# Rows of the maxima sent part by part ahead of the seam's other transfers, the next x and its statistics moved into the MLP, the output product taken by tile

### Which function is being tuned?

```python
x: (4, 512, 288); c: (4, 288); FF = 1152; H, D = 16, 18
ada = silu(c) @ W_ada + b_ada
shift_msa, scale_msa, gate_msa, shift_mlp, scale_mlp, gate_mlp = split(ada, 6)
h = layernorm(x) * (1 + scale_msa) + shift_msa
q, k, v = split(h @ W_qkv + b_qkv)               # per head
attn = softmax(einsum('blhd,bmhd->bhlm', q * D ** -0.5, k))
x = x + gate_msa * (einsum('bhlm,bmhd->blhd', attn, v) @ W_proj + b_proj)
h = layernorm(x) * (1 + scale_mlp) + shift_mlp
x = x + gate_mlp * (gelu(h @ W_fc1 + b_fc1, tanh form) @ W_fc2 + b_fc2)
```

### Which lines change?

`mrow` sends each of the three parts as soon as it is there, in place of waiting for all three. The store of a batch's second half and the load of x1 are issued behind the rows of the next batch's second group; before, they were ahead of them. The x of batch b + 2 is loaded in the MLP of batch b, behind the rows of the first group of b + 1 and the store of the first half, and VectorE takes its statistics in steps FM + 4 to FM + 7 of that MLP, one tile a step; that of batch 1 is loaded at the start and its statistics are taken in units 6 and 7 of the first pass. The normalisation of the next x moves from unit (2, 0) to units (1, 6) and (1, 7), the addition that ends a batch from unit 3 to unit 6. `add_mlp` multiplies tile by tile, the first tile on a semaphore of its own (`f2t`). Two waits of GpSimd's program are reordered. Left out of the diff: the declarations of the semaphores `f2t` and `ydt`.

```diff
@@ -177,7 +177,7 @@
 
         EARLY = 4
         LATE = [(g, n) for g in (2, 3) for n in range(EARLY if g == 2 else 0, N1)]
-        LATE_IN_UNIT = [2, 1, 1, 2, 2, 2, 1, 1] + [2, 2, 2, 2, 1, 1, 2, 2] + [1, 1]
+        LATE_IN_UNIT = [2, 1, 1, 2, 2, 2, 1, 1] + [2, 2, 2, 2, 1, 2, 1, 1] + [2, 1]
         LATE_AT = [LATE[sum(LATE_IN_UNIT[:u]):sum(LATE_IN_UNIT[:u + 1])] for u in range(NG * U)]
         assert sum(LATE_IN_UNIT) == len(LATE)
 
@@ -223,11 +223,14 @@
 
         def mrow(sp, b, p):
 
-            sp.wait_ge(mstep, 3 * (NG * b + p + 1))
-            h0 = p % 2 * 2 * G
-            for q in range(HT):
-                t0 = (p // 2 * HT + q) * P
-                for j in range(3):
+            i, h0 = NG * b + p, p % 2 * 2 * G
+            for j in range(3):
+                if j == 0:
+                    sp.wait_ge(m0, i + 1)
+                else:
+                    sp.wait_ge(mstep, 3 * i + j + 1)
+                for q in range(HT):
+                    t0 = (p // 2 * HT + q) * P
                     sp.dma_start(QS[MROW + j:MROW + j + 1, h0:h0 + 2 * G, t0:t0 + P],
                                  mr[q * 2 * G:(q + 1) * 2 * G, p % 2, j, :]).then_inc(d_mrow[p % 2], 16)
 
@@ -283,28 +286,37 @@
                 sp.dma_start(QS[i * D:(i + 1) * D, hs, :], part(j, q0)).then_inc(d_stk[g], 16)
                 sp.dma_start(KS[i * D:(i + 1) * D, hs, :], part(k, k0)).then_inc(d_stk[g], 16)
 
+        def load_xs(sp, b):
+
+            sp.wait_ge(t1, 3 * b)
+            if b > 1:
+                sp.wait_ge(t2, 4 * (b - 1))
+            sp.wait_ge(v_init, 1)
+            sp.dma_start(xs[:, :, 0:C], x[b].rearrange("(t p) c -> p t c", p=P)).then_inc(d_x, 16)
+
+        def store(sp, b, q):
+            sp.wait_ge(yt, 2 * b + q + 1)
+            sp.wait_ge(v_init, 1)
+            sp.dma_start(out[b, q * 2 * P:(q + 1) * 2 * P, :].rearrange("(t p) c -> p t c", p=P),
+                         x1[:, 2 * q:2 * q + 2, :]).then_inc(d_out, 16)
+
         def body(sp, b, more):
             mrow(sp, b, 1)
-            if more:
-                sp.wait_ge(yd, 2 * b + 1)
-                sp.wait_ge(t1, 3 * b + 3)
-                sp.wait_ge(v_init, 1)
-                sp.dma_start(xs[:, :, 0:C], x[b + 1].rearrange("(t p) c -> p t c", p=P)).then_inc(d_x, 16)
+            if b > 0:
+                store(sp, b - 1, 1)
+                sp.wait_ge(d_out, 16 * 2 * b)
+                load_x1(sp, b)
             for g in (2, 3):
                 mrow(sp, b, g)
             if more:
                 front(sp, b + 1)
                 mrow(sp, b + 1, 0)
-            for i in range(2):
-                sp.wait_ge(yt, 2 * b + i + 1)
-                sp.wait_ge(v_init, 1)
-                sp.dma_start(out[b, i * 2 * P:(i + 1) * 2 * P, :].rearrange("(t p) c -> p t c", p=P),
-                             x1[:, 2 * i:2 * i + 2, :]).then_inc(d_out, 16)
+            store(sp, b, 0)
+            if b + 2 < B:
+                load_xs(sp, b + 2)
             if more:
+                sp.wait_ge(yd, 2 * b + 4)
                 load_gate(sp, b + 1)
-                sp.wait_ge(d_out, 16 * 2 * (b + 1))
-                sp.wait_ge(v_init, 1)
-                load_x1(sp, b + 1)
 
         @block.sync
         def _(sp):
@@ -355,9 +367,11 @@
             load_gate(sp, 0)
             mrow(sp, 0, 0)
             load_x1(sp, 0)
+            load_xs(sp, 1)
             for b in range(B - 1):
                 body(sp, b, True)
             body(sp, B - 1, False)
+            store(sp, B - 1, 1)
             sp.wait_ge(d_out, 16 * 2 * B)
 
 
@@ -689,6 +703,8 @@
                               start=(m == 0 and j == 0), stop=(m == FM - 1 and j == 2))
             if t == 1:
                 i.then_inc(f2, 1)
+            elif m == FM - 1:
+                i.then_inc(f2t, 1)
 
         @block.tensor
         def _(pe):
@@ -940,17 +956,23 @@
             nc.vector.wait_ge(ln2s, TT * b + HT * (q + 1))
             aggregate_tiles(ln2a, 10 * b + 5 * q, ln2v, tiles_of(q))
 
-        def normed(b, w, src, ready, done, ts, count):
+        def normed_tiles(b, w, src, ready, done, ts, count):
 
             nc.vector.wait_ge(ready, count)
-            n = ts.stop - ts.start
             for t in range(ts.start, ts.stop):
                 nc.vector.tensor_scalar(xs[:, t, 0:C], src[:, t, 0:C], mean[:, t:t + 1], rs[:, w, t:t + 1],
                                         ALU.subtract, ALU.mult).then_inc(done, 1)
+
+        def repeat_rest(b, w, done, ts):
+
+            n = ts.stop - ts.start
             nc.vector.wait_ge(done, TT * b + ts.stop)
-
             nc.vector.tensor_copy(xs[:, ts, C:3 * P].rearrange("p t (a c) -> p t a c", c=REM),
                                   xs[:, ts, KC * P:C].unsqueeze(2).to_broadcast([P, n, 3, REM])).then_inc(xnr[w], 1)
+
+        def normed(b, w, src, ready, done, ts, count):
+            normed_tiles(b, w, src, ready, done, ts, count)
+            repeat_rest(b, w, done, ts)
 
         def split_h(b, c):
             dve = nc.vector
@@ -1067,15 +1089,19 @@
         def add_mlp(b, q):
 
             dve = nc.vector
-            dve.wait_ge(f2, STEPS * b + FM * (q + 1))
             if 2 * b + q > 0:
                 dve.wait_ge(yt, 2 * b + q)
-            dve.tensor_tensor(tmp[:, :, :], BB[q][:, :, 0:C], gate[:, 1, :].unsqueeze(1).to_broadcast([P, HT, C]),
-                              ALU.mult).then_inc(yd, 1)
+            for t in range(HT):
+                if t == 0:
+                    dve.wait_ge(f2t, 2 * b + q + 1)
+                else:
+                    dve.wait_ge(f2, STEPS * b + FM * (q + 1))
+                dve.tensor_tensor(tmp[:, t, :], BB[q][:, t, 0:C], gate[:, 1, :], ALU.mult).then_inc((ydt, yd)[t], 1)
 
         def add_scaled(b, q):
 
             dve = nc.vector
+            dve.wait_ge(ydt, 2 * b + q + 1)
             dve.wait_ge(yd, 2 * b + q + 3)
             dve.wait_ge(g_x2, 2 * b + q + 1)
             dve.tensor_tensor(x1[:, tiles_of(q), :], x1[:, tiles_of(q), :], tmp[:, :, :], ALU.add).then_inc(yt, 1)
@@ -1093,16 +1119,18 @@
                 for u in range(U):
                     for h, n in LATE_AT[p * U + u]:
                         maximum(b, h, n, late_bank(h, n))
-                    if b > 0 and (p, u) == (0, 3):
+                    if b > 0 and (p, u) == (0, 6):
                         add_scaled(b - 1, 1)
+                    if b == 0 and (p, u) in ((0, 6), (0, 7)):
+                        dve.wait_ge(d_x, 16 * 2)
+                        for t in range(u % 2 * HT, u % 2 * HT + HT):
+                            stats(1, t, xs, ln1s)
+                    if b == 0 and (p, u) == (1, 2):
+                        aggregate_first(1)
+                    if more and (p, u) in ((1, 6), (1, 7)):
+                        normed_tiles(b + 1, 0, xs, g_rs1, xn1, tiles_of(u % 2), b + 2)
                     if more and (p, u) == (2, 0):
-                        normed(b + 1, 0, xs, g_rs1, xn1, slice(0, TT), b + 2)
-                    if more and (p, u) == (1, 4):
-                        dve.wait_ge(d_x, 16 * (b + 2))
-                        for t in range(TT):
-                            stats(b + 1, t, xs, ln1s)
-                    if more and (p, u) == (1, 5):
-                        aggregate_first(b + 1)
+                        repeat_rest(b + 1, 0, xn1, slice(0, TT))
                     if more and (p, u) == (2, 3):
                         split_h(b + 1, 0)
                         dve.wait_ge(t1, 3 * b + 5)
@@ -1156,7 +1184,12 @@
                     add_mlp(b, 0)
                 if k == FM + 3:
                     add_scaled(b, 0)
+                if b + 2 < B and FM + 4 <= k < FM + 4 + TT:
+                    dve.wait_ge(d_x, 16 * (b + 3))
+                    stats(b + 2, k - FM - 4, xs, ln1s)
             add_mlp(b, 1)
+            if b + 2 < B:
+                aggregate_first(b + 2)
             if not more:
                 add_scaled(b, 1)
 
@@ -1303,15 +1336,15 @@
             gp = nc.gpsimd
             max_rest(b, 1)
             gp.wait_ge(d_gate, 16 * (b + 1))
-            if isinstance(b, int) is False or b == 0:
+            if b == 0:
                 gp.wait_ge(v_bp, 1)
             gp.tensor_tensor(gb[:, :, :], gate[:, :, :], biasB[:, 0:2, :], ALU.mult).then_inc(g_gb, 1)
+            if more:
+                inverse_std(0, ln1v, b + 2, g_rs1, slice(0, TT))
+            max_rest(b, 2)
             gp.wait_ge(g_gb, b + 1)
             gp.wait_ge(d_x1, 16 * (b + 1))
             gp.tensor_tensor(x1[:, :, :], x1[:, :, :], gb[:, 0, :].unsqueeze(1).to_broadcast([P, TT, C]), ALU.add).then_inc(g_x1, 1)
-            max_rest(b, 2)
-            if more:
-                inverse_std(0, ln1v, b + 2, g_rs1, slice(0, TT))
             max_rest(b, 3)
             if more:
                 low_h(b + 1)
```

(8 more changed lines are left out.)

### Where does the old version spend its time?

One profiled execution on the slowest core, in us unless ns is written; L12 is line 12 of the kernel. 1 busy time (PEld: TensorE's weight loads), 2 busy tenths in 40 slices (PEclk: granted clock), 3 DMA queues, 4 the chain that ended last, 5 costly groups with the idle time before them and its releaser, 6 DMA issues.

```text
span 485.3 us, 8976 instructions
## 1 busy us (share of the span) xinstructions
PE 430.5 (89%) x3365; PEld 305.4 (63%) x3365; DVE 333.6 (69%) x647; ACT 258.3 (53%) x426; POOL 137.6 (28%) x163
## 2 busy tenths in 40 slices
PE   1986488889999997899999997999999997987996
PEld 0455014456699883466699873467799863555996
DVE  3896687776578876775678875866688884545631
ACT  1121015777745355687745365696744365776553
POOL 1456012222311623231311614132302524001143
PEclk9997657999999999899999998999999998999999
DMA  8975640101356004101554005002553012000000
GB/s 236 245 241 168 154 116 13 51 1 34 100 159 152 1 27 110 40 2 34 140 147 122 2 27 147 2 2 65 155 144 80 3 57 67 3 3 1 1 24 26
DMA packets 35904, 37.66 MB, mean 78 GB/s; under 512 B 4602, under 2 KB 34001, under 8 KB 35861
## 3 DMA queue, kind: packets, MB, share of 16 engines
q1 hardware_dynamic: 35861, 37.08, 28.2%
HBM read 27.37 MB, written 9.45 MB: 76 GB/s over the span
## 4 chain that ended last, share of the span: by engine, by line
PE 59%; DVE 18%; DMA 7%; SPq 6%; issue 5%; POOL 2%; ACT 2%; POOLq 0%; DVEq 0%; ACTq 0%
PE B L688 10%; PE Cb L481 8%; PE A L435 8%; PE B L465 7%; DVE mx L1009 5%; PE A L369 5%; SPq L231 3%; PE Db L665 3%; PE Cb L665 3%; DMA QS<-mr 2%; PE Db L669 2%; PE Cb L669 2%; DMA out<-x 1%; PE B L543 1%; DMA Pr<-in_w_ada 1%
## 5 line engine op out<-in xcount | busy, mean ns | idle before, releaser
L1009 DVE TENSOR_REDUCE mx<-A 128x1 f32<-128x512 f32 x212 | 137.3, 687 | 42.3 <-PE A L435 42.2
L799 ACT ACTIVATE Pr<-B 128x1024 f32<-128x1024 f32 x128 | 128.1, 1022 | 69.4 <-PE B L465 68.8
L465 PE MATMUL B<-QS,KS 111*128 111x256 bf16 x512 | 78.7, 279 | 11.3 <-DMA QS<-mr 10.0
L435 PE MATMUL A<-KS,QS 108*128 108x512 bf16 x212 | 82.3, 395 | 6.2 <-DVE mx L1009 3.8
L465 PEld LDWEIGHTS B<-QS,KS 111*128 111x128 bf16 x512 | 47.0, 99 | 40.4 <-issue 12.1
L481 PE MATMUL Cb<-Pr,V 128*32 128x256 f32 x1024 | 71.0, 396 | 0.0
L688 PE MATMUL B<-W2H,oH 128*128 128x288 f32 x144 | 53.7, 373 | 0.2 <-POOL oL L1333 0.2
L481 PEld LDWEIGHTS Cb<-Pr,V 128*32 128x32 f32 x1024 | 27.3, 111 | 27.0 <-issue 12.8
L1288 POOL TENSOR_TENSOR qk<-FQ,qk 126x512 bf16<-126x512 f32 (+1 forms) x20 | 25.9, 1297 | 60.0 <-DVE qk L1002 56.8
L688 PE MATMUL B<-W2H,oL 128*128 128x288 f32 x144 | 42.5, 295 | 0.0
L688 PE MATMUL B<-W2L,oH 128*128 128x288 f32 x144 | 42.4, 295 | 0.0
(11 more groups left out here) (208 smaller groups left out, 895.6 us busy)
## 6 DMA issues: line engine op xcount, KB each, us to landing
QS<-qk_scratch SPq DMA_DIRECT2D x96, 72.0 KB
KS<-qk_scratch SPq DMA_DIRECT2D x96, 72.0 KB
qk_scratch<-qk SPq DMA_DIRECT2D x16, 378.0 KB
xs<-in_x SPq DMA_DIRECT2D x4, 576.0 KB, 3.9
x<-in_x SPq DMA_DIRECT2D x4, 576.0 KB, 4.6
out<-x SPq DMA_DIRECT2D x8, 288.0 KB, 2.2
QS<-mr SPq DMA_DIRECT2D x96, 2.0 KB
Pr<-in_w_ada SPq DMA_DIRECT2D x6, 216.0 KB, 5.5
```

Of the source, the lines that this page charges most:

```text
L435: pe.matmul((A[n % 2] if bank is None else bank)[:, :], QS[0:QROWS, h, qb * P:(qb + 1) * P], KS[0:QROWS, h, :], start=True, stop=True).the ...
L465: i = pe.matmul(BB[u % 2][:, j // 2, half_of(j % 2)], KS[0:MROW + 3, g * G + j, kb * P:(kb + 1) * P], QS[0:MROW + 3, g * G + j, half_of(p ...
L799: act.activation(Pr[:, u % 4, :, :], BB[u % 2][:, :, :], ACT.Exp, scale=SCALE).then_inc(ex, 1)
L1009: dve.tensor_reduce(mx[:, g % 2, column(n):column(n) + 1], (A[n % 2] if bank is None else bank)[:, :], AX, ALU.max, negate=True).then_inc( ...
```

### What were the times without the change?

| what | value |
|---|---|
| median of 3 runs | 487.81 us |
| the profiled execution: its time, its span | 487.09 us, 485.3 us |
| TensorE busy | 430.5 us (89%) |
| VectorE busy | 333.6 us (69%) |
| ScalarE busy | 258.3 us (53%) |
| GpSimd busy | 137.6 us (28%) |
| chain that ended last: PE, DVE, DMA, SyncE's queue | 59%, 18%, 7%, 6% |
| TensorE idle in `scores`, ended by the transfer of the maxima's rows | 10.0 us, 5 times, the longest 2.7 us |
| mean granted TensorE clock | 0.95 of full speed |

### Faster or slower?

The kernel now needs 0.83% more time.

The kernel takes 491.92 us (median of 4 runs, 491.64 to 492.95) where the kernel before takes 487.92 us (4 runs, 486.81 to 489.58): a ratio of 1.0083, with a 95% interval of 1.005 to 1.0115. The change makes it slower, by 4.0 us. The profiled executions span 490.1 us after and 485.3 us before, 4.8 us apart (the profiled run before, 487.09 us, was 0.8 us under its median), so the traces can be used to find the loss.

A forecast was written before the change was run, and what follows sets the result against it. It took the kernel as bound by TensorE, in a fixed order with some waits for VectorE and transfers. From 487.8 us, gains of 14 and a loss of 16 gave 490; forecast 490.2 us, range 484.5 to 495.5.

The forecast's parts named there:

- two large terms of opposite sign: Whole kernel: gains of about 14 us from seams, last batch, product and statistics, against 16 us lost to waiting for x.
- Two smaller terms: VectorE's relief in the second and third batches, counted as 3 us, and the product by tile, some 0.3 us a seam.
- wait for x in the MLP: MLPs of the first two batches: x, issued behind the rows, lands late; VectorE and TensorE stand some 8 us, 16 lost.
- The seam: Three seams: rows sent before the store and x1 remove TensorE's 2.74 us idle; counted 3 us each, 9 in all.
- the last batch: Last batch: the rows sent part by part were to give 1 to 2 us.
- The relief of VectorE in the attention: Second and third batches: statistics (1.53 us) and their aggregation leave VectorE's path; counted 3 us gained.
- The product by tile: At the seams: multiplying tile by tile was to gain some 0.3 us a seam.

### Why was the prediction right?

The forecast was 490.2 us, slower than before by half a per cent, and the kernel took 491.92 us against 487.92, 0.8% slower (ratio 1.0083, interval 1.005 to 1.0115). It was a sum of two large terms of opposite sign. Both were there, and the mechanism named for each holds in the main. Both were larger than forecast: the traces show a gain of 17.4 us where it had 14, and a loss of 22.2 where it had 16, of which 17.5 are the wait and what came with it. Two smaller terms were wrong, one of them in its sign. That the sum came out within 2 us is in part luck, as these errors nearly cancel. The largest thing that the prediction left out is TensorE's clock, on both sides of the sum.

- **The main cause of the slowdown is a wait for x in the MLP.** The load of the x of the batch after next is issued by SyncE behind the six row transfers, whose second part GpSimd makes late, and behind a store: at 171.65 us in the first batch. It lands at 175.6, while VectorE, in its fixed order, wants the first tile's statistics at 168.7 and cannot empty TensorE's banks until then. VectorE idled 6.94 and TensorE 6.71 us in the first batch, 6.98 and 6.75 in the second. With nothing but this one load issued ahead of the rows, at 151.19 us, the two MLPs went from 57.90 and 56.69 us to 48.53, and the whole to 474.61 us, where the kernel before took 490.53 in the same set. The prediction put x's issue at 172.9, its landing at 176.8 and the loss at 8 us a batch, 16 in all. Counted from the start of this MLP, which comes 1.4 us earlier in the kernel after, it forecast the landing at 46.6 us, and it came at 46.9. The two MLPs lost 9.37 and 8.16 us, 17.5 in all.

- **The loss has two parts, and the prediction had only one.** The wait itself was shorter than forecast (6.9 us on VectorE and not 8), as an addition just ahead took 1.97 us, 0.75 before, and held VectorE up by 1.2 us before it came to the wait. The rest, 2.66 and 1.41 us, came behind it: TensorE's granted clock, 1.00 up to 172 us, was 0.50 (1.2 GHz in place of 2.4) until 182.3 us, 5.5 us into dense work after the stall; in the second batch it was 0.50 for 2.8 us of dense work. Half of 5.5 and of 2.8 us, an estimate of what work at half the clock loses, is 2.75 and 1.4. With the load moved the clock stayed at 1.00 over the same stretch. The Trainium skill, "TensorE: Matmul & The Clock Gate", section "HAM oscillation — how this bites in real kernels", describes a matmul loop in which a wait for a transfer sends the array to its low clock, so that the next work starts there; this trace agrees, at 0.50 behind a wait of 6.71 us.

- **The seam gave more than its visible wait, and the rest is the clock again.** The prediction took TensorE's 2.74 idle us before the scores and called it 3 us a seam, 9 in all, and 1 to 2 us in the last batch. With only the order of the transfers changed on the kernel before, the second, third and fourth attention lost 4.16, 3.90 and 5.04 us and the first 0.60, 13.7 in all. TensorE's waits were 2.74, 2.44 and 2.38 us. Behind each of them the clock of the kernel before fell, to 0.50 from 194.8 to 198.2 us at the first seam, with TensorE busy: from the scores after the resumed ones to the next scores it took 3.65, 3.69 and 3.60 us at the three seams, where with only the order changed, and the clock at 1.00, the same work took 2.09 us each time. So the clock cost 1.5 to 1.6 us a seam, and the prediction had no term for it. In the last batch about 1.2 us more came from another wait, of 1.43 us, for the rows of the last group. This term was mis-sized by 3 us.

- **The relief of VectorE in the attention, counted as 3 us, is smaller.** The statistics took 1.53 us and stood on the chain that ended last, and with their aggregation the prediction counted 1.5 us for them in the second and in the third batch. With the load of x still ahead of the rows, and the statistics and the normalisation put back into their old units, these two attentions were longer by 0.54 and 0.50 us, 1.0 in all, and the kernel took 475.91 us in place of 474.61. Being on the chain showed who came last there, not how far behind the next one was.

- **The product by tile had the wrong sign.** The prediction counted 0.3 us gained a seam, and got it: with the product whole the attentions behind are 0.32 to 0.36 us longer, and TensorE waits for this product before the scores, 0.8 us in the three seams, where with the product by tile it does not. But in the middle of the MLP the same function serves the first half of the tokens. There two instructions take 0.81 us where one took 0.75, so that VectorE's addition to x1, three reductions behind, starts 0.06 us after GpSimd's instead of with it. It waits for the whole of it: 1.97 us where it took 0.75, and TensorE idles 1.09 us behind. With the load of x ahead of the rows, making the product whole again took the addition back to 0.75 us and three MLPs from 48.53 to 47.27 us, 2.8 us in all with what the attentions lose by it. The whole went from 474.61 to 470.84 us, of which 1.0 is the last MLP's, told below. The Trainium skill, "SBUF — State Buffer", section "SBUF: two separate sides", says that VectorE, for an operation with two inputs in SBUF, and GpSimd share a port pair under a lock that the first comer keeps for its whole instruction. The trace agrees: where GpSimd came first it took 1.42 us and VectorE 1.97, and where the two began together VectorE took 0.75 us and GpSimd 2.02.

- **The rest.** The sum of the stretches is -17.2 in the attentions, -0.2 in the tail and +22.2 in the MLPs, 4.8 us; of the last, 17.5 are the wait and the clock behind it, 3 times 1.25 the split, and 0.9 the last MLP. In that one TensorE works behind a wait of 2.16 us for ScalarE in every trace, and the clock falls near it: to 0.50 from 447.4 to 450.8 us in the kernel before, from 448.5 to 455.3 in the kernel after, in which TensorE's products right behind the wait take 1.11 us in place of 0.66. With only the load of x moved ahead of the rows the fall is as long (432.2 to 439.0 us) and this MLP lasts 38.90 us; with the product whole or the statistics back beside that, the fall is short (431.1 to 434.5 and 435.9 to 439.3 us) and it lasts 37.92 and 37.91. So the 0.9 us goes with the clock, and is not shown to be the work of any edit; why the fall is long in some traces stays open. Of the 17.2 us in the attentions 3.5 are not the order of the transfers: 1.0 is the product by tile, 1.0 the statistics, and the rest was not isolated.

### What carries over to other kernels?

A load that is moved to an earlier stage is early only if its place in the issuing queue is early too: add up what stands ahead of it in that queue, with the waits of those, and compare the landing with the moment its reader comes to it. If the reader is an engine that empties another's banks, the wait lands on both, and it can lower TensorE's clock for the work behind it: read the granted clock behind every wait of TensorE before you price the wait, for it added 1.4 to 2.7 us to waits of 6.7 us and some 1.5 us to waits of 2.4 to 2.7. And before a small operation is split or moved, see what other engine's access the operations behind it will now run into.

### What did the runs show of the hardware?

- After TensorE had stood since 170.0 us, its granted clock was still 1.00 up to 172 us, then 0.50 up to 182.3 us, of which the last 5.5 us were unbroken work. The cost behind a stall of 6.7 us was 2.66 us in one batch and 1.41 in the other.
- The clock also fell behind shorter waits, and after TensorE had resumed: in the kernel before at 194.8 us, behind a wait of 2.74 us that ended at 193.07. In that stretch 16 products by V took 1.94 us, at full clock 1.07.
- VectorE and GpSimd, each adding to x1 from two SBUF inputs, run one after the other: not held up, 0.75 and 1.42 us; held up by the other, 1.97 us for VectorE and 2.02 for GpSimd. In the kernel after 0.06 us decided that VectorE pays, where begun together it was GpSimd.
- The row transfers, 2 KB each, hold SyncE's queue 0.63 us apiece (median), and six of them, with what lies between, 4.0 us; in the MLP the wait for the second part in their midst made that 6.76 us.
